# The last group of a state-space, attention and decision-tree layer: one copy inside the tree, halves by 128 columns, stores on two queues

## The chip, the cores and the metric

The kernel runs on one core of a Trainium2 chip. The metric is the device time of one execution in microseconds, the median of several runs.

## The reference

The input is 16 images of 256 tokens. A first stage makes each token's 256 features with a state-space kernel. Then comes a linear-attention block with an MLP (fc1, exact GELU, fc2), and last the part that this case is about, a soft decision tree over all 4096 tokens:

```python
q = einsum('btd,ed->bte', x, Wq)
gate = sigmoid(q_flat @ routers.T)          # 255 inner nodes
lp = ones((BT, 256))
for level in range(8):                      # product of branch probabilities
    g = gate[:, n - 1:2 * n - 1]            # n = 2 ** level
    lp = lp * stack([1.0 - g, g])           # broadcast to (BT, 256)
ret = lp @ leaf_values
return einsum('btd,ed->bte', ret, Wout_w) + Wout_b
```

Its input is the layer norm of the sum before it, and its result is added to that sum.

## The kernel before

Five engines run programs of their own, written out by hand in the order in which they are to go; semaphores hold them together. The tokens of the second phase go in 8 groups of 512, each of 4 tiles of 128 tokens. A loop runs attention of one group, MLP of the group before and tree of the group before that side by side. The last group (LAST = 7) has no loop turn of its own: its MLP and its tree are cut into two halves of 256 tokens (h = 0 and 1), and the tail of each engine's program is a list of calls for them.

For a half h the steps are these, with the semaphore list that each step raises:

- `last_x4` (TensorE) turns the normalized tokens by four 128x128 transposes into PSUM bank 2 + h (`zxT`). `last_x4_high` (ScalarE) copies them to x4Th, rounded to fp32r (`zxh`). `last_x4_low` (VectorE) takes the difference to x4Tl (`zxl`). `last_gate` (TensorE) multiplies both by the gate weights, 12 matmuls of 128x256 (`zgt`).
- `last_tanh` (ScalarE) gives th, one activation for each of the two tiles. `last_tree` (VectorE) makes 256 leaf probabilities in 8 levels of two instructions each, alternating between lpA and lpB (`ztr`).
- `last_lT` (TensorE) turns lpB by four transposes into bank 2 + h (`zlT`). `last_leaf_high` (ScalarE) and `last_leaf_low` (VectorE) make lTh and lTl (`zlh`, `zll`). `last_leaf` (TensorE) runs 12 matmuls (`zlv`).
- `last_finish` (VectorE) adds o1 to the result of each tile (`zout`), and SyncE stores it, 128 KB a tile. o1 is the residual with the output bias; GpSimd makes it in `last_out_bias` (line 597, `zo1`), and it overwrites the o1 of group LAST - 1. So GpSimd waits for `finish(LAST - 1)` (VectorE, line 1275), the last addition of the group before, which stands in VectorE's list behind `last_leaf_low(0)`.

The end of VectorE's list is `last_tree(1, 0, LEVELS)`, `last_leaf_low(0)`, `finish(LAST - 1)`, `last_leaf_low(1)`, `last_finish(0)`, `last_finish(1)`. The end of TensorE's list is `last_gate(1)`, `last_lT(0)`, `last_leaf(0)`, `last_lT(1)`, `last_leaf(1)`.

Of the kernel before, what the change touches and what calls it, by code (L numbers as in the profile page):

```python
# [38 lines left out]
LAST = GROUPS - 1  # L39
HT = 256  # L40
# [5 lines left out]
LEVELS = 8  # L46
# [13 lines left out]
CREDIT = 64  # L60


def vit_tower(nc, logdt, inv_ar, a_im, b_ri, c_ri, n1g, n1b, qkvT, projT, proj_b, n2g, n2b, fc1T, fc1_b,
              fc2T, fc2_b, wq, routersT, leafT, woutT, wout_b, consts, out):
    with ExitStack() as ctx:
# [20 lines left out]
        def sem(name):  # L86
            s = ctx.enter_context(nc.semaphore(name))
            return s
# [37 lines left out]
        gateh, gatel = (sb(f"gate{x}", [P, KD, LEAVES], F32R) for x in "hl")  # L126
        leafh, leafl = (sb(f"leaf{x}", [P, KD, D], F32R) for x in "hl")
# [66 lines left out]
        x2 = sb("x2", [P, TT, D])  # L194
# [10 lines left out]
        x4Th, x4Tl = (sb(f"x4T{x}", [P, KD, GT], F32R) for x in "hl")  # L205
# [3 lines left out]
        lTh, lTl = (sb(f"lT{x}", [P, KD, GT], F32R) for x in "hl")  # L209
# [6 lines left out]
        PS = ps("PS", [P, 8, 512])  # L216
# [26 lines left out]
        ld_bias = sem("ld_bias")  # L243
# [15 lines left out]
        lvmm, outdone, outst = (lsem(x) for x in ("lvmm", "outdone", "outst"))  # L259
# [61 lines left out]
        def _(sp):  # L321
# [285 lines left out]
        def _(act):  # L607
# [307 lines left out]
                                   scale=1.0).then_inc(zx4[h], 1)  # L915

            def last_x4_high(h):
                act.wait_ge(zxT[h], CREDIT + 1)
                act.wait_ge(gtmm, CREDIT + LAST)
                act.activation(last_x(x4Th, h), last_out(h), ACT.Copy).then_inc(zxh[h], 1)  # L920

            def last_tanh(h):
                act.wait_ge(zv4[h], CREDIT + 2)
# [36 lines left out]
            last_tanh(1)  # L960
            last_leaf_high(0)
            last_leaf_high(1)


        @block.vector
        def _(dve):
# [303 lines left out]
            def finish(g):  # L1270
                dve.wait_ge(lvmm, CREDIT + g + 1)
                dve.wait_ge(o1done, CREDIT + g + 1)
                dve.wait_ge(outst, CREDIT + 32 * g)
                for b in range(2):
                    dve.tensor_tensor(outb[:, 2 * b:2 * b + 2, :],  # L1275
                                      PS[:, 6 + b, :].rearrange("p (t d) -> p t d", t=2),
                                      o1[:, 2 * b:2 * b + 2, :], ALU.add).then_inc(outdone, 1)
# [118 lines left out]
                                          ALU.subtract).then_inc(zx4[h], 1)  # L1396

            def last_x4_low(h):
                dve.wait_ge(zxh[h], CREDIT + 1)
                dve.wait_ge(gtmm, CREDIT + LAST)  # L1400
                dve.tensor_tensor(last_x(x4Tl, h), last_out(h), last_x(x4Th, h).bitcast(F32),
                                  ALU.subtract).then_inc(zxl[h], 1)

            def last_tree(h, first, last):
                x = last_tiles(h)
                done = ztr[h]
                if first == 0:
                    dve.wait_ge(zth[h], CREDIT + 2)
                    dve.wait_ge(lT, CREDIT + LAST)
                    dve.tensor_scalar(lpA[:, x, 1:2], th[:, x, 0:1], 1.0, None, ALU.add).then_inc(done, 1)  # L1410
                    dve.tensor_scalar(lpA[:, x, 0:1], th[:, x, 0:1], -1.0, 1.0, ALU.mult, ALU.add).then_inc(done, 1)
                for level in range(max(first, 1), last):
                    n = 2 ** level
                    src, dst = ((lpA, lpB), (lpB, lpA))[level % 2 == 0]
                    pairs = dst[:, x, 0:2 * n].rearrange("p t (n s) -> p t n s", s=2)
                    nodes = src[:, x, 0:n]
                    dve.wait_ge(done, CREDIT + 2 * level)
                    dve.scalar_tensor_tensor(pairs[:, :, :, 1], th[:, x, n - 1:2 * n - 1], 1.0, nodes,
                                             ALU.add, ALU.mult).then_inc(done, 1)
                    dve.wait_ge(done, CREDIT + 2 * level + 1)  # L1420
                    dve.scalar_tensor_tensor(pairs[:, :, :, 0], nodes, 2.0, pairs[:, :, :, 1],
                                             ALU.mult, ALU.subtract).then_inc(done, 1)

            def last_leaf_low(h):
                dve.wait_ge(zlh[h], CREDIT + 1)
                dve.wait_ge(lvmm, CREDIT + LAST)
                dve.tensor_tensor(last_x(lTl, h), last_out(h), last_x(lTh, h).bitcast(F32),
                                  ALU.subtract).then_inc(zll[h], 1)

            def last_finish(h):  # L1430
                dve.wait_ge(zo1[h], CREDIT + 1)
# [37 lines left out]
        def _(pe):  # L1469
# [284 lines left out]
            def last_transposes(src, h, done):  # L1754
                for k in range(KD):
                    for t in range(2):
                        mm = pe.transpose(PS[:, 2 + h, k * HT + t * P:k * HT + (t + 1) * P],
                                          src[:, 2 * h + t, k * P:(k + 1) * P], ident)
                mm.then_inc(done, 1)

            def last_rows_out(h, ah, al, wh, wl, done):
                for t in range(2):
                    x = slice(h * HT + t * P, h * HT + (t + 1) * P)
                    for k in range(KD):
                        mm = three(pe, last_rows(h, t), ah[:, k, x], al[:, k, x], wh[:, k, :], wl[:, k, :],
                                   k == 0, k == KD - 1)
                    mm.then_inc(done, 1)

            def last_x4(h):
                pe.wait_ge(zx4[h], CREDIT + 2)  # L1770
                last_transposes(x4, h, zxT[h])

            def last_gate(h):
                pe.wait_ge(zxh[h], CREDIT + 1)
                pe.wait_ge(zxl[h], CREDIT + 1)
                last_rows_out(h, x4Th, x4Tl, gateh, gatel, zgt[h])

            def last_lT(h):
                pe.wait_ge(ztr[h], CREDIT + 16)
                last_transposes(lpB, h, zlT[h])  # L1780

            def last_leaf(h):
                pe.wait_ge(zlh[h], CREDIT + 1)
                pe.wait_ge(zll[h], CREDIT + 1)
                last_rows_out(h, lTh, lTl, leafh, leafl, zlv[h])

            for s in range(4):
                last_fc1(s)
# [91 lines left out]
```

## Time and profile before

| | |
|---|---|
| median of 3 runs | 508.58 us (508.49, 508.58, 510.35) |
| the profiled execution | 508.74 us |
| its span, first to last instruction | 507.0 us |
| TensorE busy | 434.1 us (86%) |
| VectorE busy | 357.8 us (71%) |
| ScalarE busy | 291.1 us (57%) |
| GpSimd busy | 195.5 us (39%) |
| mean granted TensorE clock | 0.986 of full speed |

The span leaves 1.74 us of the execution's own time outside it. In the rows, PE is TensorE's matmuls, DVE is VectorE, ACT is ScalarE, POOL is GpSimd, and SPq is SyncE's queue; a granted clock of 1.00 is 2.4 GHz and 0.50 is 1.2 GHz. The names h, x and o in the rows stand for h1, x2 and o1.

### The profile page before, as it was taken

Reading aid. Unit: us, or ns where it says so; the run is one execution under the profiler, and the core shown is the slowest. Engines: PE = TensorE matmul, PEld = TensorE weight load, DVE = VectorE, ACT = ScalarE, POOL = GpSimd, SP = SyncE. Lnnn points to the kernel's source line nnn. Section 1 sums busy time; section 2 is a strip of 40 time slices with the busy share of each in tenths; the row PEclk is TensorE's granted clock in tenths of the full one; section 3 lists DMA queues with packets and bytes.
Section 4 is the critical chain, followed back from the end, with each engine's and each line's share of the span. In section 5 each row is a group of like instructions: output and inputs, shape, how many; then the busy total and the mean of one; then the engine's idle time right before and its main releaser. Section 6 shows DMA issues by size and latency. Waiting matters only on the chain.

```text
span 507.0 us, 11410 instructions
## 1 busy us (share of the span) xinstructions
PE 434.1 (86%) x3808; PEld 398.1 (79%) x3808; DVE 357.8 (71%) x870; ACT 291.1 (57%) x604; POOL 195.5 (39%) x185
## 2 busy tenths in 40 slices
PE   0047663999899999999999999999999999998974
PEld 0037653888788898888988988988988988998973
DVE  5899998995877685547476476476476576485684
ACT  3805553788876777566457457457447448446630
POOL 0497998761241210515406306306307207206001
PEclk9998997999999999999999999999999999999998
DMA  4532665344343101101002002002002001001002
GB/s 125 184 127 75 166 170 172 95 137 138 112 121 100 63 22 43 41 1 43 1 1 83 0 0 83 0 0 83 0 0 83 0 0 41 0 0 43 3 0 84
DMA packets 39903, 30.95 MB, mean 61 GB/s; under 512 B 19520, under 2 KB 35264, under 8 KB 39872
## 3 DMA queue, kind: packets, MB, share of 16 engines
q1 hardware_dynamic: 29312, 27.81, 17.9%
q10 hardware_dynamic: 10560, 2.75, 2.3%
q8 instruction: 16, 0.26, 0.2%
q14 instruction: 15, 0.12, 0.1%
HBM read 17.97 MB, written 12.58 MB: 60 GB/s over the span
## 4 chain that ended last, share of the span: by engine, by line
PE 69%; DVE 17%; issue 5%; ACT 4%; POOL 2%; DMA 1%; DVEq 1%; SPq 0%; POOLq 0%; ACTq 0%
PE PS L315 18%; PE PS L317 18%; PE PS L316 18%; PE PS L1488 5%; PE PS L1598 3%; PE PS L1530 3%; PE PS L1480 3%; DVE M L1052 2%; DVE Mb L1044 2%; DVE XY L976 2%; DVE lTl L1215 1%; DVE PS L976 1%; PE PS L1497 1%; DVE outb L1275 1%; DVE PS L1044 1%
## 5 line engine op out<-in xcount | busy, mean ns | idle before, releaser
L1244 DVE TENSOR_TENSOR gl<-PS,gh 128x512 fp32r<-128x512 f32 x56 | 38.7, 690 | 62.2 <-ACT gh L811 34.4
L808 ACT ACTIVATE PS<-PS,fc1bias 128x512 f32<-128x512 f32 x56 | 36.7, 656 | 75.2 <-PE PS L317 74.3
L315 PE MATMUL PS<-fc2h,gh 128*128 128x256 f32 x256 | 73.7, 288 | 2.9 <-DVE gl L1244 1.5
L542 POOL TENSOR_SCALAR pst<-mv 128x4 f32<-128x4 f32 x15 | 4.2, 282 | 185.3 <-DVE pst L1228 185.3
L317 PE MATMUL PS<-fc2l,gh 128*128 128x256 f32 x256 | 71.5, 279 | 0.0
L316 PE MATMUL PS<-fc2h,gl 128*128 128x256 f32 x256 | 71.4, 279 | 0.0
L315 PE MATMUL PS<-x2Th,fc1h 128*128 (+2 forms) x144 | 54.4, 378 | 0.0
L315 PEld LDWEIGHTS PS<-fc2h,gh 128*128 128x128 f32 x256 | 48.0, 188 | 7.0 <-DVE pst L1228 1.6
L316 PE MATMUL PS<-x2Th,fc1l 128*128 (+2 forms) x144 | 53.0, 368 | 0.0
L317 PE MATMUL PS<-x2Tl,fc1h 128*128 (+2 forms) x144 | 52.9, 367 | 0.0
L1480 PE MATMUL PS<-M,Wa 128*64 128x64 f32 x512 | 35.1, 237 | 16.7 <-DVE M L1052 14.8
L316 PEld LDWEIGHTS PS<-fc2h,gl 128*128 128x128 f32 x256 | 48.2, 188 | 1.0
L317 PEld LDWEIGHTS PS<-fc2l,gh 128*128 128x128 f32 x256 | 48.0, 188 | 0.0
L1480 PEld LDWEIGHTS PS<-M,Wa 128*64 128x64 f32 x512 | 32.2, 146 | 19.6 <-DVE M L1052 12.8
L811 ACT ACTIVATE gh<-PS 128x512 fp32r<-128x512 f32 x56 | 33.6, 599 | 2.8
L1480 PE MATMUL PS<-M,Wb 128*64 128x64 f32 x512 | 34.3, 233 | 0.0
L1480 PEld LDWEIGHTS PS<-M,Wb 128*64 128x64 f32 x512 | 32.2, 149 | 0.0
L1540 PE MATMUL PS<-routraw,wqraw 128*128 128x256 f32 x8 | 3.8, 654 | 32.1 <-DMA fc2raw<-in_fc2T 32.1
L317 PEld LDWEIGHTS PS<-x2Tl,fc1h 128*128 128x128 f32 x144 | 27.1, 188 | 4.7
L494 POOL TENSOR_TENSOR Wa<-craw,U 128x768 f32<-128x768 f32 x16 | 25.7, 1607 | 9.9 <-PE PS L1480 7.7
L315 PEld LDWEIGHTS PS<-x2Th,fc1h 128*128 128x128 f32 x144 | 27.1, 189 | 2.5
L316 PEld LDWEIGHTS PS<-x2Th,fc1l 128*128 128x128 f32 x144 | 27.2, 189 | 2.3
(233 smaller groups left out, 1402.7 us busy)
## 6 DMA issues: line engine op xcount, KB each, us to landing
h<-h_scratch SPq DMA_DIRECT2D x16, 256.0 KB, 3.7
q_scratch<-qe SPq DMA_DIRECT2D x16, 256.0 KB, 2.2
qf<-q_scratch SPq DMA_DIRECT2D x16, 256.0 KB, 2.9
out_tokens<-outb SPq DMA_DIRECT2D x14, 256.0 KB, 2.3
h_scratch<-tokev ACTq DMA_DIRECT2D x10, 256.0 KB, 3.0
craw<-in_c_ri SPq DMA_DIRECT2D x16, 128.0 KB, 2.6
craw<-in_c_ri SPq DMA_DIRECT2D x32, 64.0 KB, 2.4
h_scratch<-tokev SPq DMA_DIRECT2D x6, 256.0 KB, 2.8
```

Of the source, the lines that this page charges most:

```text
L315: pe.matmul(dst, ah, bh, start=start, stop=False, **kw)
L316: pe.matmul(dst, al, bh, start=False, stop=False, **kw)
L317: return pe.matmul(dst, ah, bl, start=False, stop=stop, **kw)
L494: pool.tensor_tensor(w[:, par, :, :, 1:ND].rearrange("p h c d -> p d h c"), c, u, ALU.mult).then_inc(wdone, 1)
L808: act.activation(bank(j % 2), bank(j % 2), ACT.Gelu, bias=fc1bias[:, j:j + 1]).then_inc(gact, 1)
L811: act.activation(gh[:, j % 2, :], bank(j % 2), ACT.Copy).then_inc(gact, 1)
L976: link(dve.tensor_tensor(out_, a, b, op))
L1044: dve.tensor_tensor(to, x, w, ALU.mult).then_inc(vdone, 1)
L1244: dve.tensor_tensor(gl[:, j % 2, :], bank(j % 2), gh[:, j % 2, :].bitcast(F32), ALU.subtract).then_inc(gldone, 1)
L1480: mm = pe.matmul(dst, w[:, par, i, :, :].rearrange("p c d -> p (c d)"), M[:, par, i, :, :].rearrange("p a e -> p (a e)"), start=x == 0, st ...
L1488: mm = pe.transpose(PS[:, b + k, t * P:(t + 1) * P], src[:, t, k * P:(k + 1) * P], ident)
L1530: mm = pe.matmul(PS[:, sums_bank(c), k * (P + 1):(k + 1) * (P + 1)], key, value, start=half == 0 and k == 0, stop=half == 1, skip_group_ch ...
```

## The change

Four edits, all in the last group.

1. `last_leaf_low(0)` stands between levels 4 and 5 of the second half's tree on VectorE; it stood behind the tree.
2. For the second half alone, the transposes into PSUM signal after each 128 columns of the source, that is after each two of the four, and go to two banks (3, then 2). The ScalarE copy and the VectorE difference become two instructions of 128x256 each, in the gate step and in the leaf step.
3. The matmuls of `last_rows_out` go over k (the 128 rows of the contraction) on the outside and over the two tiles on the inside; for the second half the waits on `high` and `low` are for each k.
4. The stores of image 2 LAST stay on SyncE; those of image 2 LAST + 1 are issued by ScalarE, with a semaphore of their own.

```diff
+        def last_turned(h, k):
+            return PS[:, 2, k * HT:(k + 1) * HT] if h == 0 else PS[:, (3, 2)[k], 0:HT]
...
             for half in range(HALVES):
-                for c in range(2):
-                    sp.wait_ge(zout[half], CREDIT + c + 1)
-                    sp.dma_start(out[2 * LAST + c, half * P:(half + 1) * P, :],
-                                 x2[:, 2 * half + c, :]).then_inc(outst, 16)
-            sp.wait_ge(outst, CREDIT + 32 * LAST + 64)
+                sp.wait_ge(zout[half], CREDIT + 1)
+                sp.dma_start(out[2 * LAST, half * P:(half + 1) * P, :], x2[:, 2 * half, :]).then_inc(outst, 16)
+            sp.wait_ge(outst, CREDIT + 32 * LAST + 32)
+            sp.wait_ge(lastst, 32)
...
             def last_leaf_high(h):
-                act.wait_ge(zlT[h], CREDIT + 1)
                 act.wait_ge(lvmm, CREDIT + LAST)
-                act.activation(last_x(lTh, h), last_out(h), ACT.Copy).then_inc(zlh[h], 1)
+                if h == 0:
+                    act.wait_ge(zlT[h], CREDIT + 1)
+                    act.activation(last_x(lTh, h), last_out(h), ACT.Copy).then_inc(zlh[h], 1)
+                else:
+                    for k in range(KD):
+                        act.wait_ge(zlT[h], CREDIT + k + 1)
+                        act.activation(lTh[:, k, HT:2 * HT], last_turned(h, k), ACT.Copy).then_inc(zlh[h], 1)
+
+            def last_store(half):
+                act.wait_ge(zout[half], CREDIT + 2)
+                act.dma_start(out[2 * LAST + 1, half * P:(half + 1) * P, :], x2[:, 2 * half + 1, :]).then_inc(lastst, 16)
...
             last_tree(0, 4, LEVELS)
-            last_tree(1, 0, LEVELS)
+            last_tree(1, 0, 5)
             last_leaf_low(0)
+            last_tree(1, 5, LEVELS)
             finish(LAST - 1)
...
-            def last_rows_out(h, ah, al, wh, wl, done):
-                for t in range(2):
-                    x = slice(h * HT + t * P, h * HT + (t + 1) * P)
-                    for k in range(KD):
+            def last_rows_out(h, high, low, ah, al, wh, wl, done):
+                for k in range(KD):
+                    if h == 1 or k == 0:
+                        pe.wait_ge(high, CREDIT + k + 1)
+                        pe.wait_ge(low, CREDIT + k + 1)
+                    for t in range(2):
+                        x = slice(h * HT + t * P, h * HT + (t + 1) * P)
                         mm = three(pe, last_rows(h, t), ah[:, k, x], al[:, k, x], wh[:, k, :], wl[:, k, :],
                                    k == 0, k == KD - 1)
-                    mm.then_inc(done, 1)
+                        if k == KD - 1:
+                            mm.then_inc(done, 1)
```

`last_x4_high`, `last_x4_low` and `last_leaf_low` are cut for h = 1 in the same way as `last_leaf_high`; line numbers after the change are 2 to 31 higher.

On VectorE, from level 5 of the second half's tree on, before the change (lTl<-PS,lTh is `last_leaf_low`, outb is `finish(LAST - 1)`):

```order
L1421 SCALAR_TENSOR_TENSOR lpB<-lpA,lpB 128x2x32 [waits ztr1]
L1418 SCALAR_TENSOR_TENSOR lpA<-th,lpB 128x128 [waits ztr1]
L1421 SCALAR_TENSOR_TENSOR lpA<-lpB,lpA 128x128 [waits ztr1]
L1418 SCALAR_TENSOR_TENSOR lpB<-th,lpA 128x256 [waits ztr1]
L1421 SCALAR_TENSOR_TENSOR lpB<-lpA,lpB 128x256 [waits ztr1]
L1427 TENSOR_TENSOR lTl<-PS,lTh 128x2x256 [waits lvmm,zlh0]
L1275 TENSOR_TENSOR outb<-PS,o_132 128x512 [waits outst,o1done,lvmm]
L1275 TENSOR_TENSOR outb<-PS,o_132 128x512
L1427 TENSOR_TENSOR lTl<-PS,lTh 128x2x256 [waits lvmm,zlh1]
```

The same place after the change, from the last instruction of level 4:

```order
L1445 SCALAR_TENSOR_TENSOR lpA<-lpB,lpA 128x2x16 [waits ztr1]
L1452 TENSOR_TENSOR lTl<-PS,lTh 128x2x256 [waits zlh0,lvmm]
L1442 SCALAR_TENSOR_TENSOR lpB<-th,lpA 128x2x32 [waits ztr1]
L1445 SCALAR_TENSOR_TENSOR lpB<-lpA,lpB 128x2x32 [waits ztr1]
L1442 SCALAR_TENSOR_TENSOR lpA<-th,lpB 128x128 [waits ztr1]
L1445 SCALAR_TENSOR_TENSOR lpA<-lpB,lpA 128x128 [waits ztr1]
L1442 SCALAR_TENSOR_TENSOR lpB<-th,lpA 128x256 [waits ztr1]
L1445 SCALAR_TENSOR_TENSOR lpB<-lpA,lpB 128x256 [waits ztr1]
L1293 TENSOR_TENSOR outb<-PS,o_132 128x512 [waits outst,o1done,lvmm]
L1293 TENSOR_TENSOR outb<-PS,o_132 128x512
L1457 TENSOR_TENSOR lTl<-PS,lTh 128x256 [waits zlh1,lvmm]
L1457 TENSOR_TENSOR lTl<-PS,lTh 128x256 [waits zlh1]
```

The first half's lTl moved from behind six tree instructions to ahead of them, and the second half's became two instructions of 256 elements.

On TensorE, the transposes of the second half's leaf probabilities (L1757) and the first matmuls of `last_leaf(1)`, before:

```order
L1757 MATMUL PS<-const,lpB 128x128 [waits ztr1]
L1757 MATMUL PS<-const,lpB 128x128 x3
L315 MATMUL PS<-leafh,lTh 128x256 [waits zll1,zlh1]
L316 MATMUL PS<-leafh,lTl 128x256
L317 MATMUL PS<-leafl,lTh 128x256
L315 MATMUL PS<-leafh,lTh 128x256
L316 MATMUL PS<-leafh,lTl 128x256
L317 MATMUL PS<-leafl,lTh 128x256
L315 MATMUL PS<-leafh,lTh 128x256
L316 MATMUL PS<-leafh,lTl 128x256
L317 MATMUL PS<-leafl,lTh 128x256
```

And after, where the transposes are L1788:

```order
L1788 MATMUL PS<-const,lpB 128x128 [waits ztr1]
L1788 MATMUL PS<-const,lpB 128x128 x3
L318 MATMUL PS<-leafh,lTh 128x256 [waits zll1,zlh1]
L319 MATMUL PS<-leafh,lTl 128x256
L320 MATMUL PS<-leafl,lTh 128x256
L318 MATMUL PS<-leafh,lTh 128x256
L319 MATMUL PS<-leafh,lTl 128x256
L320 MATMUL PS<-leafl,lTh 128x256
L318 MATMUL PS<-leafh,lTh 128x256 [waits zll1,zlh1]
L319 MATMUL PS<-leafh,lTl 128x256
```

The matmuls keep their number and kind; a second wait on `zll` and `zlh` stands ahead of the seventh.

On ScalarE, the end of the program before:

```order
L920 ACTIVATE x4Th<-PS 128x2x256 [waits gtmm,zxT1]
L927 ACTIVATE th<-PS,pst_143 128x256 [waits zgt1,tree,zv41]
L927 ACTIVATE th<-PS,pst_143 128x256 [waits zgt1]
L933 ACTIVATE lTh<-PS 128x2x256 [waits lvmm,zlT0]
L933 ACTIVATE lTh<-PS 128x2x256 [waits lvmm,zlT1]
```

And after, from the second half's tanh (L934) on:

```order
L934 ACTIVATE th<-PS,pst_143 128x256 [waits zgt1,tree,zv41]
L934 ACTIVATE th<-PS,pst_143 128x256 [waits zgt1]
L941 ACTIVATE lTh<-PS 128x2x256 [waits zlT0,lvmm]
L945 ACTIVATE lTh<-PS 128x256 [waits zlT1,lvmm]
L945 ACTIVATE lTh<-PS 128x256 [waits zlT1]
L949 DMA out_tokens<-x_123 128x256 [waits zout0]
L949 DMA out_tokens<-x_123 128x256 [waits zout1]
```

The last copy is two, and two stores follow; ScalarE issues no DMA there before the change.

## Rows read from the trace of the kernel before

**Rows 1.** The page: its span line, and the chain that ended last.

```profile
span 507.0 us, 11410 instructions
...
PE 69%; DVE 17%; issue 5%; ACT 4%; POOL 2%; DMA 1%; DVEq 1%; SPq 0%; POOLq 0%; ACTq 0%
```

**Rows 2.** The chain in order of time, 491 to 507: start, us, what.

```profile
491.23 0.48 ACT th L927
...
495.66 0.69 DVE lTl L1427
496.36 0.14 issue
496.49 0.43 PE PS L315
...
500.16 0.61 ACT lTh L933
...
500.79 0.70 DVE lTl L1427
...
501.63 0.36 PE PS L315
...
503.27 0.42 DVE x L1434
```

**Rows 3.** Timeline of DVE: start, us, line, out<-in, [idle before <-releaser].

```profile
488.70 0.69 DVE L1401 TENSOR_TENSOR x4Tl<-PS,x4Th 128x512 fp32r<-128x512 f32 x1
489.31 0.18 DVE L1418 SCALAR_TENSOR_TENSOR lpA<-th,lpB 128x32 f32<-128x32 f32 x1
...
493.45 0.19 DVE L1421 SCALAR_TENSOR_TENSOR lpA<-lpB,lpA 128x32 f32<-128x32 f32 x1
493.68 0.23 DVE L1418 SCALAR_TENSOR_TENSOR lpB<-th,lpA 128x64 f32<-128x64 f32 x1
...
495.32 0.42 DVE L1421 SCALAR_TENSOR_TENSOR lpB<-lpA,lpB 128x256 f32<-128x256 f32 x1
...
496.26 1.28 DVE L1275 TENSOR_TENSOR outb<-PS,o 128x512 f32<-128x512 f32 x2
...
501.40 0.75 DVE L1434 TENSOR_TENSOR x<-PS,o 128x256 f32<-128x256 f32 x2
```

**Rows 4.** Timeline of PE, same columns.

```profile
491.87 0.66 PE L1757 MATMUL PS<-const,lpB 128*128 128x128 f32 x4 [0.68 <-DVE lpB L1421]
...
499.07 1.05 PE L1757 MATMUL PS<-const,lpB 128*128 128x128 f32 x4
...
502.96 0.28 PE L317 MATMUL PS<-leafl,lTh 128*128 128x256 f32 x1
```

**Rows 5.** Timeline of ACT, same columns.

```profile
481.36 0.39 ACT L895 ACTIVATE gh<-PS 128x256 fp32r<-128x256 f32 x1
...
492.56 0.60 ACT L933 ACTIVATE lTh<-PS 128x512 fp32r<-128x512 f32 x1 [0.86 <-PE PS L1757]
```

**Rows 6.** Timeline of POOL, same columns.

```profile
497.68 2.50 POOL L597 TENSOR_TENSOR o<-h,woutbias 128x512 f32<-128x512 f32 x2 [9.89 <-DVE outb L1275]
```

**Rows 7.** Two stretches: us, busy of each engine, granted clock, DMA share, GB/s.

```profile
497.00:498.00 1.00, 1.00 (x6) 1.00 (x6) 0.54 (x1) 0.00 (x0) 0.32 (x1) 0.50 0.00 0
...
502.20:503.30 1.10, 1.03 (x10) 0.83 (x8) 0.46 (x2) 0.00 (x0) 0.00 (x0) 1.00 0.50 155
```

**Rows 8.** Timeline of SP's queue: the third and the fourth store.

```profile
503.11 1.63 SPq L442 DMA_DIRECT2D out_tokens<-x  x1
...
504.78 0.43 SPq L442 DMA_DIRECT2D out_tokens<-x  x1
```

**Rows 9.** DMA: the stretch 502.3 to 503, then issues to landing (median us).

```profile
q8 instruction: 1, 0.02, 16.1%
...
out_tokens<-x SPq DMA_DIRECT2D x1, 128.0 KB, 1.8
```

**Rows 10.** Line 699, the ten stores of the first phase that ACT issued.

```profile
DMA to landing us min/median/max: 2.6/3.0/5.2
```

More of the change, by code:

```diff
@@ L242, in vit_tower @@
         b1copied, staged = sem("b1copied"), sem("staged")
-        ld_bias = sem("ld_bias")
+        ld_bias, lastst = sem("ld_bias"), sem("lastst")
         st1, r1done, xh1 = lsem("st1"), lsem("r1done"), lsem("xh1")
@@ L917, in last_x4_high @@
             def last_x4_high(h):
-                act.wait_ge(zxT[h], CREDIT + 1)
                 act.wait_ge(gtmm, CREDIT + LAST)
-                act.activation(last_x(x4Th, h), last_out(h), ACT.Copy).then_inc(zxh[h], 1)
+                if h == 0:
+                    act.wait_ge(zxT[h], CREDIT + 1)
+                    act.activation(last_x(x4Th, h), last_out(h), ACT.Copy).then_inc(zxh[h], 1)
+                else:
+                    for k in range(KD):
+                        act.wait_ge(zxT[h], CREDIT + k + 1)
+                        act.activation(x4Th[:, k, HT:2 * HT], last_turned(h, k), ACT.Copy).then_inc(zxh[h], 1)
             def last_tanh(h):
@@ L930, in last_leaf_high @@
             def last_leaf_high(h):
-                act.wait_ge(zlT[h], CREDIT + 1)
                 act.wait_ge(lvmm, CREDIT + LAST)
-                act.activation(last_x(lTh, h), last_out(h), ACT.Copy).then_inc(zlh[h], 1)
+                if h == 0:
+                    act.wait_ge(zlT[h], CREDIT + 1)
+                    act.activation(last_x(lTh, h), last_out(h), ACT.Copy).then_inc(zlh[h], 1)
+                else:
+                    for k in range(KD):
[4 more added lines that the diff above has]
+                act.dma_start(out[2 * LAST + 1, half * P:(half + 1) * P, :], x2[:, 2 * half + 1, :]).then_inc(lastst, 16)
             last_gelu(0)
@@ L962, in _ @@
             last_leaf_high(1)
+            last_store(0)
+            last_store(1)
         @block.vector
@@ L1398, in last_x4_low @@
             def last_x4_low(h):
-                dve.wait_ge(zxh[h], CREDIT + 1)
                 dve.wait_ge(gtmm, CREDIT + LAST)
-                dve.tensor_tensor(last_x(x4Tl, h), last_out(h), last_x(x4Th, h).bitcast(F32),
-                                  ALU.subtract).then_inc(zxl[h], 1)
+                if h == 0:
+                    dve.wait_ge(zxh[h], CREDIT + 1)
+                    dve.tensor_tensor(last_x(x4Tl, h), last_out(h), last_x(x4Th, h).bitcast(F32),
+                                      ALU.subtract).then_inc(zxl[h], 1)
+                else:
+                    for k in range(KD):
+                        dve.wait_ge(zxh[h], CREDIT + k + 1)
+                        dve.tensor_tensor(x4Tl[:, k, HT:2 * HT], last_turned(h, k), x4Th[:, k, HT:2 * HT].bitcast(F32),
+                                          ALU.subtract).then_inc(zxl[h], 1)
             def last_tree(h, first, last):
@@ L1424, in last_leaf_low @@
             def last_leaf_low(h):
-                dve.wait_ge(zlh[h], CREDIT + 1)
                 dve.wait_ge(lvmm, CREDIT + LAST)
-                dve.tensor_tensor(last_x(lTl, h), last_out(h), last_x(lTh, h).bitcast(F32),
-                                  ALU.subtract).then_inc(zll[h], 1)
+                if h == 0:
+                    dve.wait_ge(zlh[h], CREDIT + 1)
+                    dve.tensor_tensor(last_x(lTl, h), last_out(h), last_x(lTh, h).bitcast(F32),
+                                      ALU.subtract).then_inc(zll[h], 1)
+                else:
+                    for k in range(KD):
+                        dve.wait_ge(zlh[h], CREDIT + k + 1)
+                        dve.tensor_tensor(lTl[:, k, HT:2 * HT], last_turned(h, k), lTh[:, k, HT:2 * HT].bitcast(F32),
+                                          ALU.subtract).then_inc(zll[h], 1)
             def last_finish(h):
@@ L1756, in last_transposes @@
                     for t in range(2):
-                        mm = pe.transpose(PS[:, 2 + h, k * HT + t * P:k * HT + (t + 1) * P],
+                        mm = pe.transpose(last_turned(h, k)[:, t * P:(t + 1) * P],
                                           src[:, 2 * h + t, k * P:(k + 1) * P], ident)
-                mm.then_inc(done, 1)
-            def last_rows_out(h, ah, al, wh, wl, done):
-                for t in range(2):
-                    x = slice(h * HT + t * P, h * HT + (t + 1) * P)
-                    for k in range(KD):
+                    if h == 1 or k == KD - 1:
+                        mm.then_inc(done, 1)
+            def last_rows_out(h, high, low, ah, al, wh, wl, done):
+                for k in range(KD):
+                    if h == 1 or k == 0:
[3 more added lines that the diff above has]
+                        x = slice(h * HT + t * P, h * HT + (t + 1) * P)
                         mm = three(pe, last_rows(h, t), ah[:, k, x], al[:, k, x], wh[:, k, :], wl[:, k, :],
                                    k == 0, k == KD - 1)
-                    mm.then_inc(done, 1)
+                        if k == KD - 1:
+                            mm.then_inc(done, 1)
             def last_x4(h):
@@ L1773, in last_gate @@
             def last_gate(h):
-                pe.wait_ge(zxh[h], CREDIT + 1)
-                pe.wait_ge(zxl[h], CREDIT + 1)
-                last_rows_out(h, x4Th, x4Tl, gateh, gatel, zgt[h])
+                last_rows_out(h, zxh[h], zxl[h], x4Th, x4Tl, gateh, gatel, zgt[h])
             def last_lT(h):
@@ L1782, in last_leaf @@
             def last_leaf(h):
-                pe.wait_ge(zlh[h], CREDIT + 1)
-                pe.wait_ge(zll[h], CREDIT + 1)
-                last_rows_out(h, lTh, lTl, leafh, leafl, zlv[h])
+                last_rows_out(h, zlh[h], zll[h], lTh, lTl, leafh, leafl, zlv[h])
             for s in range(4):
```

## The prediction

> **What bounds the kernel now.** I read the page first. Its chain ends in TensorE's matmuls for 69% of the span and in VectorE's work for 17% [rows 1]. That is a mean over stages, and the change touches only the last 16 us. So I read the chain in order of time from 491 us on, and beside it the timelines of the five engines there. The reader is to see that from 491.23 on nothing overlaps on the chain [rows 2]: tanh of the second half (ScalarE), its eight tree levels (VectorE, up to 495.32 + 0.42 = 495.74, rows 3), then at 495.66 `last_leaf_low(0)`, a copy of the first half that has nothing to do with that tree but stands behind it. TensorE starts the first half's leaf matmuls only at 496.49. They delay the second half's transposes, which are done at 499.07 + 1.05 = 500.12 [rows 4], though their input was ready at 495.74. A copy on ScalarE (500.16), a difference on VectorE (500.79), 12 matmuls (501.63) and the last addition (503.27 to 503.69) follow one by one. The stores end the span at 507.0.
>
> Two things stand beside the chain. TensorE was idle from 491.87 + 0.66 = 492.53 to 496.49 [rows 2, 4], and from 497 to 498 its granted clock is 0.50, the 1.2 GHz level. At 502.2 it is 1.00 again [rows 7]. And GpSimd starts o1 only at 497.68, after both outb additions of VectorE (496.26 + 1.28 = 497.54), and needs 2.50 for the two halves, until 500.18 [rows 3, 6]. Today nobody waits for it, since the last addition comes at 503.27.
>
> **The change part by part.** I follow the engines forward from 493.45, where the second half's level 4 has its last instruction [rows 3].
>
> *Copy inside the tree.* `last_leaf_low(0)` needs ScalarE's lTh, ready at 492.56 + 0.60 = 493.16 [rows 5]. VectorE reaches it at 493.45 + 0.19 − 0.08 = 493.56; the 0.08 is the overlap seen where the next instruction starts at 495.66 before 495.74. So it doesn't wait, with 0.4 us to spare. The same insertion is in the first half's tree: the copy of 488.70 lets the next level start at 489.31, 0.61 later, where two levels otherwise follow at 0.23 (493.45 to 493.68) [rows 3]. The tree resumes at 494.17 for 493.68 and is 0.49 late: its last instruction starts at 495.81 and ends at 496.23.
>
> *First half's matmuls.* They start 0.69 + 0.14 after the copy's start [rows 2]: 493.56 + 0.83 = 494.39, 2.1 us earlier. TensorE's gap shrinks from 3.96 to 1.86 us, and at the end of the shorter gap the trace of before still has it at the high level: it is at 1.00 in the last stretch, after a gap of 1.5 us (500.12 to 501.63) [rows 4, 7]. At that level the 12 take what the last 12 take, 501.63 to 502.96 + 0.28 = 503.24, or 1.61, and end at 496.00. At the low level they take 499.07 − 496.49 = 2.58 and end at 496.97. I take the high one, since 1.86 us lies nearer to the gap of 1.5 than to that of 3.96.
>
> *Second half's transposes.* They can start at 496.23 + 0.05 = 496.28 (rows 4 wait for the same tree). The four take 0.66 and one takes 0.27, so they follow at 0.13, and the first bank's two are done 0.40 after the start, at 496.68, the second's at 496.94.
>
> *Copies by 128 columns.* A ScalarE copy of 256 elements takes 0.39 [rows 5] against 0.61 for the whole: 496.70 to 497.09, the second to about 497.48. VectorE is now not free: the two outb additions, which lay under the slow matmuls, start behind the tree at 495.81 + 0.34 = 496.15 (0.34 as from 495.32 to 495.66) and end at 497.43. The two differences follow, 0.42 each (the form of the last addition, rows 2): 497.43 to 497.85 and, with the 0.08 of overlap, to 498.19. TensorE starts the first six matmuls at 497.85 + 0.14 = 497.99, three quarters of a us of work, in which the second difference becomes ready. All 12 end at 497.99 + 1.61 = 499.60. Before it was 503.24.
>
> *The new bound.* VectorE's last additions need GpSimd's o1. GpSimd starts 0.14 after outb, as now: 497.57; the halves are ready at 498.82 and 500.07. The first half's two additions go 498.96 to 499.71. The second half's start at 500.07 + 0.14 = 500.21 (I take the 0.14 of the other direction for this handover, which no row shows; bounds 0.02, the step from ScalarE at 500.77 to VectorE at 500.79 in rows 2, and 0.3) and take 0.75 as a pair [rows 3]: 500.96. The last addition ends 503.69 − 500.96 = 2.73 us earlier, and TensorE's end at 499.60 leaves 0.6 of slack. That slack hides the new order of the matmuls, in which tile 0 is ready after nine and not after six.
>
> *The gate step.* It is cut in the same way, at equal cost within 0.1 us: two differences take 0.75 − 0.08 = 0.67 on VectorE for 0.61, and the tree that follows can't start before ScalarE's tanh (491.23 + 0.48), whose matmuls start a little sooner with half of the columns. I take nothing; bounds −0.1 and +0.2.
>
> *Stores.* SyncE's third store was held in issue for 1.63 us from 503.11, so the last was issued at 504.78, 1.09 after its data; a store takes 0.43 to issue when it isn't held [rows 8]. It landed 1.8 later, and 507.0 − 506.58 = 0.42 stands behind it [rows 9]. In that time one DMA engine was taken by an instruction fetch (16.1% of 16 engines for 0.7 us) [rows 9]. Two stores on each queue never put a third behind two. Issue at 501.00, landing 2.0 later (above the 1.8, since four stores now lie closer together; ScalarE's in the first phase, twice as large, took 2.6 to 5.2, rows 10), 0.42 at the end: 503.42.
>
> The span loses 507.0 − 503.42 = 3.58, of which 2.73 is the overlap and 0.85 the stores. On the profiled execution's own 508.74 that gives 505.16. That execution lies 0.16 above the median of 508.58; the same step below gives 505.0. I forecast 505.1, between the two.
>
> Here the Trainium skill speaks against one term. Its page "DMA: Bandwidth & Descriptors", section "Issuing engines are not separate DMA queues", says that DMAs from several engines run on the same 16 DMA engines, and that a second issuer saves only the time to issue. By that rule the second queue would save the 0.43 of one issue and not the hold; the sum would be 505.5.
>
> **The rivals.**
>
> *The stores keep their old tail.* If the hold comes from the busy DMA engine and not from the third place in the queue, it comes back in some form on either queue. For it: the fetch and the hold lie together [rows 8, 9]. Against it: the fetch belongs to a place in a program, and the first pair of stores would meet it now. With the whole old tail the span ends at 500.96 + 507.0 − 503.69 = 504.27, and the time is 508.74 − 2.73 = 506.0. A milder form: the hold stays and only one issue of 0.43 is saved, 505.5. The page named above would have this milder form.
>
> *The clock stays low.* If the gap of 1.86 us, or the one before it, is enough to bring TensorE to 0.50 and it stays there, the first half's matmuls end at 496.97, the first bank is turned 0.63 later (one at 0.42, the next 0.21 behind), at 497.60, copied at 498.01, its difference made at 498.45, and the matmuls run from 498.59 for 11 x 0.215 + 0.42 = 2.79 to 501.38. The last addition ends at 501.82, 0.86 later than forecast: 506.0. If only the first half's are slow, GpSimd still decides, and nothing is lost.
>
> *Old tail and low clock together*: 506.0 + 0.86 = 506.9.
>
> *The overlap is eaten up.* VectorE stalls inside the tree, because lTh comes more than 0.4 us late, or GpSimd's handover is slow; each tenth is a tenth. Gain around 1 us: 507.5.
>
> *Slower: ScalarE's store lands late.* It decides alone once 501.00 + landing + 0.42 passes 507.0, a landing over 5.6 us. The longest of ScalarE's ten took 5.2 [rows 10]; with a hold of 1.20 (1.63 − 0.43) on top it is 6.4, and the span is 507.8: time 509.4. Against it: half the bytes and an idle engine.
>
> **How the numbers follow.** 0.5% of 508.58 is 2.54 us, about what a measurement of this kernel can tell from no change; the bound of faster is 506.04. Forecast 0.42 (its own range 504.4 to 505.8: handover and gate step up to 0.3, landing 1.8 to 2.5), only the issue saved 0.10, old tail 0.18, low clock 0.12, both 0.08, eaten up 0.07, slower 0.03. Faster is the first two and half of the two cases at 506.0, whose 0.30 lie on the bound: 0.67. Slower by over 0.5% would need 511.1, which only the last case reaches, if it is worse than priced: 0.03. The rest, 0.30, is within 0.5%. The range 504.4 to 507.0 leaves out the last two cases and the upper part of the one with both.
>
> **What the profile after would show.** `last_leaf_low(0)` near 493.6 and the first half's matmuls near 494.4, at a granted clock of 1.00 (0.50 is the clock rival). Outb right behind the tree, and the second half's two differences directly behind outb. GpSimd's o1 near 497.6, and the last two additions released by it and not by TensorE; if TensorE releases them, the matmuls were slow. Four stores of about 0.4 us of issue, none held (a held one is the old tail), the last issued near 501.0 and landed near 503. A stall of VectorE in front of `last_leaf_low(0)` would prove the first step wrong.

## The result and the profile after

The changed kernel takes 506.62 us (median of 8 runs, 506.16 to 507.76); the kernel before, measured again beside it, 508.99 us (8 runs, 507.88 to 510.35). The ratio is 0.9951, 95% interval 0.9935 to 0.9967: 2.4 us or 0.49% faster. A second series gave 0.9953 (0.9941 to 0.9965). I had forecast 505.1 and a range of 504.4 to 507.0. The time lies in the range, and 1.5 us above the forecast. It also lies above 506.04, the bound from which I had called the kernel faster, with a chance of 0.67: the gain stays just short of the half per cent that I had named as the limit.

The profiled execution took 506.28 us, its span is 504.5. These are the span line of the profile's page and the shares of the chain of work that ended last:

```profile
span 504.5 us, 11417 instructions
...
PE 69%; DVE 17%; issue 5%; ACT 4%; POOL 2%; DMA 1%; DVEq 1%; SPq 0%; ACTq 0%; POOLq 0%
```

They are the same as before the change [rows 1] and say nothing about the last 16 us. VectorE's timeline of the changed kernel does:

```profile
492.03 0.16 DVE L1434 TENSOR_SCALAR lpA<-th 128x2 f32<-128x2 f32 x1
...
493.75 0.19 DVE L1445 SCALAR_TENSOR_TENSOR lpA<-lpB,lpA 128x32 f32<-128x32 f32 x1
493.86 0.68 DVE L1452 TENSOR_TENSOR lTl<-PS,lTh 128x512 fp32r<-128x512 f32 x1
494.46 0.21 DVE L1442 SCALAR_TENSOR_TENSOR lpB<-th,lpA 128x64 f32<-128x64 f32 x1
...
496.43 1.28 DVE L1293 TENSOR_TENSOR outb<-PS,o 128x512 f32<-128x512 f32 x2
498.50 0.76 DVE L1457 TENSOR_TENSOR lTl<-PS,lTh 128x256 fp32r<-128x256 f32 x2 [0.79 <-ACT lTh L945]
499.17 0.75 DVE L1464 TENSOR_TENSOR x<-PS,o 128x256 f32<-128x256 f32 x2
500.47 0.76 DVE L1464 TENSOR_TENSOR x<-PS,o 128x256 f32<-128x256 f32 x2 [0.56 <-POOL o L599]
```

The copy (493.86) starts 0.11 after the last instruction of level 4 (493.75). From that instruction to the first of level 5 (494.46) it is now 0.71, where 0.23 stood [rows 3], so the copy costs the tree 0.48. The last two additions are released by GpSimd (POOL), whose row answers to [rows 6]:

```profile
497.85 2.53 POOL L599 TENSOR_TENSOR o<-h,woutbias 128x512 f32<-128x512 f32 x2 [9.63 <-DVE outb L1293]
```

It ends at 500.38, and VectorE goes on at 500.47. For [rows 4, 7], here are TensorE's timeline and two stretches with the granted clock (the third figure from the end, ahead of the DMA share):

```profile
494.69 0.55 PE L318 MATMUL PS<-leafh,lTh 128*128 128x256 f32 x1 [1.86 <-DVE lTl L1452]
...
497.17 0.41 PE L320 MATMUL PS<-leafl,lTh 128*128 128x256 f32 x1
497.38 0.75 PE L1788 MATMUL PS<-const,lpB 128*128 128x128 f32 x4
499.07 0.36 PE L318 MATMUL PS<-leafh,lTh 128*128 128x256 f32 x1 [0.94 <-DVE lTl L1457]
```

```profile
494.80:495.80 1.00, 1.00 (x5) 1.00 (x6) 0.90 (x4) 0.00 (x0) 0.00 (x0) 0.50 0.00 0
...
499.20:500.20 1.00, 1.00 (x9) 1.00 (x10) 0.71 (x3) 0.00 (x0) 1.00 (x1) 1.00 0.99 335
```

The gap is the forecast one, 1.86 us, but behind it TensorE runs at 1.2 GHz (0.50), and the first half's matmuls take 497.38 − 494.69 = 2.69 us, as slowly as before (2.58). The next two rows are from the end of the program: the last store of ScalarE's queue, and the instruction fetch in the stretch 500.2 to 501.2 (packets, MB, share of 16 DMA engines' time):

```profile
501.26 1.05 ACTq L949 DMA_DIRECT2D out_tokens<-x  x1
```

```profile
q8 instruction: 1, 0.02, 9.8%
```

The fetch has again met the stores (9.8% of 16 engines for 1 us is 1.57 us of one), and a store is again held in issue, 1.05 us where ScalarE's first store took 0.36, only on another queue. From the end of the last addition, 500.47 + 0.76 = 501.23, to the end of the span there are 3.27 us. Before there were 3.27 as well (503.69 to 507.0; the span is 506.96 to the hundredth).

So the 2.5 us between the two spans have three parts. From the second half's first tree instruction to the end of the last addition, 11.96 − 9.20 = 2.76 are gained (491.73 to 503.69 before, 492.03 to 501.23 after). The stores give nothing. And 0.3 is lost because this execution reached that tree later (492.03 for 491.73).

### The profile page after: what moved, and what is told of

Read it like the earlier page. It is cut to its first block, busy times and chain, and to the rows that moved or that the text cites. A ratio compares the mean times of both kernels' runs of the same rounds, so it can differ in the third digit from the quotient of the medians.

```text
span 504.5 us, 11417 instructions
## 1 busy us (share of the span) xinstructions
PE 436.6 (87%) x3808; PEld 400.5 (79%) x3808; DVE 357.8 (71%) x872; ACT 291.0 (58%) x606; POOL 195.2 (39%) x185
## 4 chain that ended last, share of the span: by engine, by line
PE 69%; DVE 17%; issue 5%; ACT 4%; POOL 2%; DMA 1%; DVEq 1%; SPq 0%; ACTq 0%; POOLq 0%
PE PS L318 18%; PE PS L320 18%; PE PS L319 17%; PE PS L1519 5%; PE PS L1511 4%; PE PS L1629 3%; PE PS L1561 3%; DVE XY L994 2%; DVE M L1070 2%; DVE Mb L1062 2%; DVE lTl L1233 1%; PE PS L1528 1%; DVE PS L994 1%; DVE outb L1293 1%; ACT lTh L805 1%
```

## The experiments

I ran twelve more kernels, of which e11_after_again is the changed kernel once more. Each has one profile. The table has what two windows of that profile give, beside the measured time: **T** is from the second half's first tree instruction to the end of the last addition, **S** from there to the end of the span (the stores). T and S leave out whatever happened before the tree, which moves from one execution to the next. The last column says whether the 16 KB instruction fetch was under way during the last four stores.

| kernel | median us | ratio to before, 95% | T | S | instruction fetch and the stores |
|---|---|---|---|---|---|
| before | 508.6 to 509.0 | 1 | 11.96 | 3.27 | together |
| changed | 506.62 | 0.9951 (0.9935 to 0.9967) | 9.20 | 3.27 | together |
| e1_move_only | 507.14 | 0.9963 (0.9946 to 0.9980) | 11.26 | 2.09 | over before the last |
| e2_halves_only | 508.24 | 0.9991 (0.9980 to 1.0003) | 11.40 | 3.09 | together |
| e3_queues_only | 508.54 | 0.9997 (0.9983 to 1.0010) | 11.94 | 2.34 | together |
| e4_pad | 512.02 | 1.0054 (1.0032 to 1.0075) | 15.65 | 2.17 | apart |
| e5_own_o1 | 508.54 | 0.9986 (0.9974 to 0.9998) | 9.73 | 2.50 | together |
| e6_one_queue | 506.25 | 0.9946 (0.9928 to 0.9965) | 9.31 | 2.64 | together |
| e7_warm | 504.52 | 0.9919 (0.9903 to 0.9936) | 9.15 | 2.18 | apart |
| e8_pad12 | 505.26 | 0.9929 (0.9910 to 0.9948) | 9.18 | 2.19 | apart |
| e9_own_after_tree | 505.72 | 0.9935 (0.9916 to 0.9954) | 8.91 | 3.40 | together |
| e10_warm_own_after_tree | 504.34 | 0.9916 (0.9903 to 0.9929) | 8.32 | 2.21 | apart |
| e11_after_again | 506.24 | 0.9953 (0.9941 to 0.9965) | 9.14 | 3.17 | together |
| e12_before_warm | 506.90 | 0.9967 (0.9956 to 0.9978) | 10.47 | 2.09 | apart |

**The parts alone.** The move of one call in the kernel before:

```diff
-            last_tree(1, 0, LEVELS)
+            last_tree(1, 0, 5)
             last_leaf_low(0)
+            last_tree(1, 5, LEVELS)
```

> The kernel before with one edit: last_leaf_low(0) between levels 4 and 5 of the second half's tree. Theory 'overlap': the move is worth most of the whole change. From the rows of before: tree end 0.49 late at 496.23, the first half's slow matmuls end at 496.97, transposes 498.02, copy 498.65, difference 499.36, matmuls from 499.50, last addition about 501.55 instead of 503.69: 2.1 us, or 2.7 us if the first half's matmuls run at the high clock and GpSimd's o1 decides. Ratio to before 0.9947 to 0.996. Rival 'additive': the halves by 128 columns are worth about as much as the move, so the move alone gives about 1.2 us (0.9976).

The edits 2 and 3 alone (transposes, copies, differences and matmuls by 128 columns):

> The kernel before with the second half's transposes, copies and differences by 128 columns and the k-outer matmuls, and nothing else. Theory 'overlap': the chain from the transposes on gets shorter by about 0.9 us (transposes' first bank 0.43 earlier, copy 0.39 for 0.61, difference 0.42 for 0.70, first matmul 500.68 for 501.63): ratio 0.998. In the whole change most of this is hidden behind GpSimd's o1, so move plus halves should be less than the sum of both alone. Rival 'additive': the sum of both alone equals the two together.

Edit 4 alone, with the diff of the stores that stands with the change:

> The kernel before with two of the four last stores issued by ScalarE, and nothing else. My forecast had 0.85 us for it (0.9983). Theory now, after the profile of the changed kernel (last addition to span end 3.27 us for 3.31): nothing (1.000, within 0.2 us), because a DMA engine is taken by the instruction fetch during the stores and a store is held in issue on whichever queue it comes from; the span should again end about 3.3 us after the last addition.

The move alone is worth 0.37%, 1.9 us, most of the whole change. The halves give 0.09% and the queues 0.03%, neither to be told from nothing. The sum of the three is 0.49%, the measured whole. So the medians don't show that part of the halves' gain is lost behind GpSimd, as I expected; at this width (0.16% to either side for the whole) they couldn't. The profile of e1 is that of its slowest execution of 12 (509.21 us; the others go down to 505.43). It shows the rival of the low clock, in three stretches and VectorE's last addition:

```profile
497.00:498.00 1.00, 1.00 (x6) 1.00 (x6) 0.92 (x3) 0.00 (x0) 0.00 (x0) 0.50 0.00 0
499.40:500.40 1.00, 1.00 (x6) 0.68 (x4) 0.36 (x1) 0.00 (x0) 0.50 (x1) 0.50 0.00 0
502.30:503.30 1.00, 1.00 (x6) 1.00 (x6) 0.20 (x1) 0.00 (x0) 0.09 (x1) 0.50 0.32 97
```

```profile
504.92 0.42 DVE L1434 TENSOR_TENSOR x<-PS,o 128x256 f32<-128x256 f32 x1 [0.79 <-PE PS L317]
```

Both sets of leaf matmuls ran at 0.50, though TensorE was busy from 496.73 to 500.48, and T is 11.26 for the 9.8 worked out. In the profile of e5, further down, the clock was 0.50 from 498.5 on and so for the second set too. For the halves alone, TensorE's rows are:

```profile
499.20 1.05 PE L1782 MATMUL PS<-const,lpB 128*128 128x128 f32 x4
500.99 0.36 PE L318 MATMUL PS<-leafh,lTh 128*128 128x256 f32 x1 [0.73 <-DVE lTl L1452]
```

From the second half's transposes to its first leaf matmul it is 500.99 − 499.20 = 1.79 for 501.63 − 499.07 = 2.56 [rows 2, 4]: 0.77 of the 0.9 expected.

**The stores, and the fetch.** Edit 4 taken back from the changed kernel:

> The changed kernel with its four last stores all on SyncE's queue, as before the change. My forecast's term: 0.85 us slower than the changed kernel (ratio to before 0.9968). Theory now: a store on a queue behind two that wait for the DMA engine taken by the fetch is held 1.6 us, on two queues 1.05, so the tail after the last addition is 3.3 to 3.6 us for 3.27: 0 to 0.4 us slower than the changed kernel (0.995 to 0.996).

And the instruction fetch moved, by semaphore increments on TensorE that nobody waits for:

```diff
             last_lT(0)
+            for _ in range(48):          # 12 in e8_pad12
+                apart(pe)
             last_leaf(0)
```

> The changed kernel with 48 additional semaphore increments on TensorE's sequencer between the first half's last transposes and its leaf matmuls, where TensorE waits for 1.9 us anyway; no result depends on them. Theory 'fetch': the 16 KB instruction fetch that fell on the last stores (at 500.3 in the changed kernel, 1.6 us on one DMA engine) belongs to a place in TensorE's program, so it now comes 48 instructions earlier, near 495 to 498; the last four stores are issued in 0.34 to 0.43 us each, and the span ends 2.3 to 2.6 us after the last addition instead of 3.27: 0.7 to 0.9 us faster than the changed kernel. Rival 'traffic': the hold comes from the number of stores in flight; it stays, and so does the time. If the increments take longer than the wait, TensorE's leaf matmuls start late, which the profile shows.

> The changed kernel with 12 semaphore increments in the same gap of TensorE (0.146 us each in the run with 48, so 1.75 us into 1.86). It moves the instruction fetch 12 instructions earlier, to about the start of the second half's leaf matmuls (near 499.2), and nothing else. Theory 'fetch makes the tail': the fetch ends before the last two stores are sent, none is held over 0.45 us, the tail after the last addition is 2.2 to 2.5 us, and the median falls by 0.8 to 1.0 against the changed kernel: ratio 0.993. Rival 'the tail is landing time anyway': the tail stays at 3.1 or more.

48 increments don't fit into the gap. They take 7 us, as the profile of e4_pad shows at the first matmul behind them:

```profile
500.19 0.55 PE L318 MATMUL PS<-leafh,lTh 128*128 128x256 f32 x1 [7.01 <-issue]
```

So its time says nothing about the fetch, but its S does: 2.17. e8_pad12 shows it without the loss. The first row below is its fetch, in the stretch 495.4 to 496.4; the others are its last stores (line, queue, ns min/median/max) and their time from issue to landing:

```profile
q8 instruction: 1, 0.02, 5.8%
```

```profile
L444 SPq DMA_DIRECT2D out_tokens<-x x2: 344/344/344, 500.5 to 501.8; - x2
L949 ACTq DMA_DIRECT2D out_tokens<-x x2: 351/354/357, 500.8 to 502.1; - x2
...
DMA to landing us min/median/max: 1.7/1.7/1.7
```

No store is held, each lands in 1.7, and S is 2.19 for 3.27. Only TensorE's program differs, so the fetch is taken to be TensorE's own. The median is lower than the changed kernel's by about 0.2% (0.9929 for 0.9951 and 0.9953), with intervals that overlap; it is S that shows the effect. Over all profiles: where the fetch is apart from the stores, S is 2.17 to 2.21 with two queues (e4, e7, e8, e10) and 2.09 with one (e12). In e1, with one queue, the fetch ran from 502.9 to 504.3, ahead of the last store's issue at 505.37, and S is 2.09 as well. Where they are together it is 2.3 to 3.4, with one queue (2.64, 3.09, 3.27) and with two (2.34, 2.50, 3.17, 3.27, 3.40) alike. The longest, that of e9, has no store held in issue. Its stores of ScalarE's queue, and their landing:

```profile
L949 ACTq DMA_DIRECT2D out_tokens<-x x2: 352/354/356, 500.5 to 501.8; - x2
...
DMA to landing us min/median/max: 2.9/2.9/2.9
```

They land 2.9 us after issue for 1.7 in e8. So a held issue is one form of the delay and not what it consists of. e6_one_queue is not slower than the changed kernel (0.9946 and 0.9951). The theory 'fetch' holds, and edit 4 is worth nothing that can be seen here. I don't know why 12 increments moved the fetch by 5 us and not by the time of 12 instructions.

**The clock.** Fourteen matmuls that nobody reads, in TensorE's gap:

```diff
             last_lT(0)
+            for _ in range(14):          # 32 in e12_before_warm
+                pe.matmul(PS[:, 3, HT:2 * HT], x4Th[:, 0, 0:P], gateh[:, 0, :], start=True, stop=True)
             last_leaf(0)
```

> The changed kernel with 14 matmuls of 128x256 whose result nobody reads, in the gap of TensorE between the first half's last transposes and its leaf matmuls (14 x 0.117 = 1.64 us into 1.86 us). Theory 'clock': the granted clock stays at 1.00 for both sets of leaf matmuls, the first half's take 1.6 us and not 2.6, and the second half's transposes wait for the tree; then VectorE's outb and GpSimd's o1 decide, the last addition comes at most 0.3 us earlier than in the profile of the changed kernel, but the slow executions, in which both sets ran at 0.50, are gone: the spread over runs shrinks and the median falls by 0.3 to 0.8. The 28 more instructions also take the fetch off the last stores (tail 2.2 to 2.5 us for 3.27), another 0.8: ratio to before 0.992 to 0.994. Rival: the clock costs nothing since it is hidden behind GpSimd, and only the fetch moves: 0.9935 with the same spread.

> The kernel before with 32 unread matmuls of 128x256 in TensorE's gap of 3.96 us ahead of the first half's leaf matmuls (3.74 us), and nothing else. Theory: before the change the low clock was on the path: first half's matmuls 1.6 for 2.6 us and transposes 0.66 for 1.05, so the last addition comes 1.3 to 1.4 us earlier (from the second half's first tree instruction 10.6 for 11.96), and the fetch leaves the last stores, 0.8 to 1.1 us: 2.1 to 2.5 us together, ratio 0.995 to 0.996, nearly the whole gain of the change by itself. Rival: the clock is worth little here because it is low in few executions, only the fetch counts: 0.998.

In e7_warm the clock stays at 1.00, and VectorE's last four additions show who decides then:

```profile
494.20:495.20 1.00, 1.00 (x10) 1.00 (x10) 0.90 (x4) 0.00 (x0) 0.00 (x0) 1.00 0.00 0
```

```profile
498.46 0.76 DVE L1464 TENSOR_TENSOR x<-PS,o 128x256 f32<-128x256 f32 x2 [0.80 <-POOL o L599]
499.70 0.76 DVE L1464 TENSOR_TENSOR x<-PS,o 128x256 f32<-128x256 f32 x2 [0.48 <-POOL o L599]
```

T is 9.15 for 9.20: the clock is hidden behind GpSimd, as the forecast had it. e7 gains 0.3% or 1.6 us on the changed kernel. By the profiles 1.1 us of it is the fetch (S 2.18). The rest is not settled. The times scatter less: the six of e7 lie within 0.83 us, those of the changed kernel within 1.60 (8 executions) and 1.07 (6). But e7's profile also reached the second half's tree 0.7 earlier than that of the changed kernel (491.31 for 492.03), for reasons ahead of the last group. In the kernel before nothing hides the clock. With 32 matmuls in its gap e12 has T 10.47 for 11.96. These are a stretch of its first half's leaf matmuls and its last addition:

```profile
497.00:498.00 1.00, 1.00 (x11) 1.00 (x10) 0.61 (x2) 0.00 (x0) 0.24 (x1) 1.00 0.00 0
...
501.86 0.42 DVE L1434 TENSOR_TENSOR x<-PS,o 128x256 f32<-128x256 f32 x1 [0.21 <-PE PS L317]
```

Between the two profiles the low clock alone is worth 1.49 us of T, and S fell by 1.2. The median fell by less than the 2.7 of both, by 1.7 (0.33%), and missed the expected 0.995 to 0.996. One reason could be that not every execution of the kernel before has the low clock in that place; the times alone don't show it. e12 has the original order and gets two thirds of the change's gain.

**GpSimd as the new bound.** The last group's o1 goes to a buffer of its own, so that it needn't wait for outb:

```diff
-                pool.wait_ge(outdone, CREDIT + 2 * LAST)
-                pool.tensor_tensor(o1[:, x, :], h1[:, x, :], ...
+                pool.wait_ge(ztr[1], CREDIT + 16)      # this wait not in e5_own_o1
+                pool.tensor_tensor(x1[:, x, :], h1[:, x, :], ...
...
-                    dve.tensor_tensor(x2[:, 2 * h + t, :], last_rows(h, t), o1[:, 2 * h + t, :],
+                    dve.tensor_tensor(x2[:, 2 * h + t, :], last_rows(h, t), x1[:, 2 * h + t, :],
```

> The changed kernel with the last group's o1 in a buffer of its own (x1, free by then), so that GpSimd needn't wait for VectorE's outb. Theory 'GpSimd is the new bound': the second half's additions are released by TensorE and no longer by GpSimd; where the first half's matmuls run at the low clock, as in the profile of the changed kernel (TensorE released its tile within 0.1 us of GpSimd), this is worth only 0.1 us; at the high clock up to 0.9. On the median 0.1 to 0.5 us faster than the changed kernel: ratio to before 0.994 to 0.995. Rival 'GpSimd never decides': profile unchanged in who releases whom apart from the one wait, ratio 0.995.

> The changed kernel with the last group's o1 in a buffer of its own, and GpSimd waiting for the end of the second half's tree instead of for outb. The run e5_own_o1 let GpSimd start inside the first half's tree, and two VectorE instructions took 1.2 us for 0.17. Theory 'GpSimd blocks VectorE's two-buffer instructions, and is the new bound only by a little': the stall is gone, o1 is ready 1.2 us earlier, TensorE releases the last additions; from the second half's first tree instruction to the end of the last addition 9.0 to 9.1 us for 9.2 with the first half's matmuls at the low clock. Ratio to before 0.994 to 0.995, as the changed kernel. Rival: the longer time of e5_own_o1 came from the buffer itself, and this run is as slow (0.9986).

> The run before in this list plus the 14 unread matmuls of e7_warm. In e7_warm GpSimd released both pairs of last additions (waits of 0.80 and 0.48 us) and TensorE had finished before. Theory: with both limits off, the last addition follows TensorE: from the second half's first tree instruction to the end of the last addition 8.2 to 8.5 us for 9.15, tail 2.2; 0.7 to 0.9 us faster than e7_warm, ratio to before 0.990 to 0.991. Rival: VectorE's own list (outb, two differences, four additions in order) then binds, and the gain is under 0.4 us (0.9915).

e5_own_o1 missed its expectation and is 0.35% slower than the changed kernel. GpSimd began o1 inside the first half's tree. These are its row and VectorE's of the same moment in e5:

```profile
488.79 2.52 POOL L598 TENSOR_TENSOR x<-h,woutbias 128x512 f32<-128x512 f32 x2
...
488.84 1.26 DVE L1441 SCALAR_TENSOR_TENSOR lpA<-th,lpB 128x8 f32<-128x8 f32 x1
490.14 1.19 DVE L1444 SCALAR_TENSOR_TENSOR lpA<-lpB,lpA 128x8 f32<-128x8 f32 x1
```

The first in the changed kernel, for comparison:

```profile
488.23 0.17 DVE L1442 SCALAR_TENSOR_TENSOR lpA<-th,lpB 128x8 f32<-128x8 f32 x1
```

Each of the two ended when one of GpSimd's two instructions did: 2.1 us lost on the path. Both engines read two SBUF tensors there. The Trainium skill has a rule on its page "SBUF — State Buffer", section "Who interferes with whom": a VectorE instruction with two SBUF inputs and a GpSimd instruction that reads SBUF lock each other out of a shared port for the whole instruction. These rows agree; VectorE's differences and additions, with one input in PSUM, lost nothing beside GpSimd (499.17, 0.75 for two, in the changed kernel; 0.75 in rows 3 without GpSimd). With o1 behind the tree (e9) the stall is gone, TensorE releases the last additions (at 500.99, after 0.56), and T is 8.91. The ratio is 0.9935, a little better than expected, although S was 3.40. With the clock held as well (e10) it is again TensorE that releases them:

```profile
496.84 2.52 POOL L599 TENSOR_TENSOR x<-h,woutbias 128x512 f32<-128x512 f32 x2 [8.44 <-DVE lpB L1445]
...
499.78 0.75 DVE L1464 TENSOR_TENSOR x<-PS,x 128x256 f32<-128x256 f32 x2 [0.56 <-PE PS L320]
```

T is 8.32, 0.83 less than in e7_warm, as expected. In the medians (504.34 and 504.52, on different chips) that gain is not seen, and the expected ratio, 0.990 to 0.991, was missed: e10's profile reached its tree 0.9 later than e7's, for reasons ahead of the last group. e10 has the lowest median of all, 0.84% below before (0.71 to 0.97), and beats both kernels; that it beats e7_warm is not shown. One more run of the changed kernel served as a reference:

> The changed kernel once more, for a comparison on the chip of this list and more executions: 0.995, with executions between 505.5 and 508.5, since the phase of TensorE's clock and of the instruction fetch differ from one execution to the next.

## Why the prediction held, and where it missed

*The copy inside the tree: right.* It cost 0.48 us in the tree for 0.49, the first half's matmuls started 0.83 behind the copy's start, and alone it brings 1.9 of the 2.4 us (e1).

*The clock behind the shorter gap: wrong.* I took 1.00 because 1.86 us lay nearer to a gap of 1.5. In both profiles of the changed kernel the clock was 0.50 during most of those matmuls. The length of the gap doesn't order it: the clock fell 1.4 us into this gap (494.27, after transposes that ended at 492.83), in e2 1.0 us into a gap of 3.95 (493.58 after 492.56), and before the change only at 496.63, when the matmuls behind the gap had begun. The first half's matmuls ended at 497.58 and not at 496.0. It cost nothing, because the forecast's other half was right, *GpSimd decides anyway*: 9.23 us was forecast for T (491.73 to 500.96), 9.20 and 9.14 came, and 9.15 at the high clock. The overlap's term was 2.73 us, measured 2.76. That it came out so well with the clock wrong is the case named under the clock rival, only the first half's matmuls slow, and it is close to luck, as the next point shows.

*The slack of TensorE: too large.* I gave it 0.6 us under GpSimd. There was none (tile 0 ready at 500.09 + 0.28 = 500.37, GpSimd at 500.38), since the low clock took it. In e6_one_queue TensorE came last instead: it released the last additions, and T was 9.31.

*The stores: the step that failed.* "Two stores on each queue never put a third behind two" was true and without effect. 0.85 us was forecast. The tail stayed at 3.27. e3 and e6 show in the times that the number of queues changes nothing, and e12 that the short tail comes with one queue too. The fetch of TensorE's instructions changes it, by 1.1 us. I had that fetch in my rows and had written the old tail down as a rival at 506.0, with a chance of 0.18; that rival, with the first half's matmuls slow under GpSimd, is what came. By the Trainium skill, "DMA: Bandwidth & Descriptors", section "Issuing engines are not separate DMA queues", a second issuer saves issue time only. S of 2.09 with one queue (e12) and 2.17 to 2.21 with two agrees. It shows no saving of issue time either, but the last two additions of e12 come 0.64 us apart, so that no issue was waited for there. On the fetch, the Trainium skill, "Runtime: NRT & Kernel Launch", section "Instruction fetch mechanics", says that the cost of crossing a block of 16 KiB is mostly hidden. For TensorE this trace agrees: its last matmuls start at 500.20, 500.32 and 500.44, 0.12 apart, while the fetch is under way. For the stores of this kernel the measurement differs, by the 1.1 us.

*What else is missing.* 0.85 of the 1.5 us between forecast and median is the stores. 0.4 more is the kernel before, whose median was 508.99 beside this series and 508.58 in the one that I forecast from. Taken as gains, I had forecast 3.5 us and 2.4 were measured; less the stores, 0.3 is missing, as much as the changed kernel's profile reached its tree later. Why it did is not settled: executions reach the second half's tree between 491.3 and 494.1 in these profiles, though the kernels do nearly the same until then (e5, with its stall, left out), and a forecast from one execution can't be better than that.

*The gate step.* From the second half's h1 addition to its first tree instruction it takes 492.03 − 485.23 = 6.80 us, before 491.73 − 484.81 = 6.92. That is 0.12 shorter, where I took nothing, with −0.1 as the bound.

## What to carry to other kernels

In a serial tail, look for the engine that waits for an instruction that has nothing to do with it but stands ahead in another engine's list; moving that one instruction gave about three quarters of this change by the medians. Before a second queue is built for held stores, look for what the DMA engines are doing while a store is held: here one of them had an instruction fetch, which twelve idle increments moved away. And when a gap of the tensor engine is shortened, don't count on the higher clock behind it, but ask which other engine decides in either case.

## What the runs showed of the hardware

- A 16 KB instruction fetch that falls on the last stores makes the time from the last addition to the end 2.3 to 3.4 us instead of 2.1 to 2.2 (14 profiles). The stores then land 2.9 us after issue for 1.7 (e9, e8), also where none is held in issue.
- TensorE's granted clock was at 0.50 behind gaps of 1.86 and 3.96 us, and stayed there in e1 through 3.7 busy us, then 1.5 idle, then 12 matmuls; 14 unread matmuls in the gap of 1.86 (e7) and 32 in that of 3.96 (e12) kept it at 1.00.
- VectorE instructions with two SBUF inputs took 1.26 and 1.19 us for 0.17 beside a GpSimd addition in SBUF (e5); with one input in PSUM they lost nothing (changed kernel).
- One semaphore increment on TensorE's sequencer takes 0.146 us (7.01 us for 48, e4).
